# Attention of a window kernel: one step for a pair of patches and four heads, instead of one step per patch

### What is the reference?

```python
C, H, W = (8 images of) 256, 96, 96;  HEADS, WS = 8, 12;  HD = 32;  L = WS * WS      # 144
freq = jnp.abs(dct2(x))                       # -> noise_mask by a 3x3 convolution, batch norm, sigmoids
qkv = (win @ qkv_w.T + qkv_b).reshape(-1, L, 3, HEADS, HD).transpose(2, 0, 3, 1, 4)  # 64 windows an image
q, k, v = (qkv[0], qkv[1], qkv[2])
attn = jnp.einsum('bhld,bhmd->bhlm', q, k) * SCALE
attn = jax.nn.softmax(attn + bias[None], axis=-1)
out = jnp.einsum('bhlm,bhmd->bhld', attn, v)...
out = out @ proj_w.T + proj_b
x_lpe = (conv2d(x, lpe_w, groups=C, pad=1) + lpe_b) * lpe_scale * noise_mask
freq2 = dct2(out_as_image + x_lpe)
gate = jax.nn.sigmoid(5.0 * (jnp.abs(freq2) - freq2.mean(axis=(2, 3), keepdims=True)))
y = batchnorm(conv2d(x + idct2(freq2 * gate), fr_w))
return jax.nn.gelu(y, approximate=False)
```

### What was edited?

A step G now holds both patches of a pair for one group of four heads, so there are 512 steps. It has eight main tiles of scores and one further tile, which holds the 16 left-over queries of both patches and all four heads on all 128 partitions: nine chunks where two steps before had ten. The q and k tiles and the buffer of transposed weights are single instead of double, and the score buffers number three instead of four. The transposes of the main tiles of the two patches go one after the other through the same PSUM bank (bank 5), which ScalarE empties between them; that bank and bank 6 then take the product with V. The eight main score matmuls of step G + 3 stand ahead of the product with V of step G. ScalarE gets two further small copies for each q tile and each first V tile. The frequency stages compute as before, with seven instead of eight buffers of one kind.

```diff
-LC = 5
-NT = NP * 4
+LC = 2 * HG + 1
+FEW = L - 128
+NT = NP * 2
...
-        sp = [carve("a", LC, L) for _ in range(4)]
-        pt = [carve("a", HG + 1, L) for _ in range(2)]
-        rest = [carve("a", LC, 32) for _ in range(4)]
+        sp = [carve("a", LC, L) for _ in range(3)]
+        pt = carve("a", 2, HG, L)
+        ptf = carve("a", L)
+        rest = [carve("a", 2, FEW) for _ in range(3)]
+        early = [carve("a", 2 * HG, FEW) for _ in range(3)]
...
+        psS = [[ps[:, j, L * v:L * v + L] for v in range(2)] for j in range(HG)]
+        psTM = ps[:, 5, :].rearrange("p (h q) -> p h q", h=HG)
+        psTL = ps[:, 4, 0:128]
+        psTR = ps[:, 4, 128:128 + L]
+        psF = ps[:, 4, 128 + L:128 + 2 * L]
+        psO = [ps[:, bank, 0:L] for bank in (5, 6)]
+        psBoth = ps[:, 5:7, 0:L]
+        psRow, psTurn = 3, 4
...
+        chunk_order = [2 * j + v for j in (3, 2, 1, 0) for v in range(2)] + [2 * HG]
+        def few_row(j):
+            return 32 * (HG - 1 - j)
+        def pieces_of(G):
+            P = G // 2
+            if G % 2 == 0:
+                made = [("q", 1, P + 1), ("k", 1, P + 1), ("v", 0, P + 1)]
+            else:
+                made = [("q", 0, P + 2), ("k", 0, P + 2), ("v", 1, P + 1)]
+            return [m for m in made if 0 <= m[2] < NPAIR]
...
@@ GpSimd @@
+                def normalise(X):
+                    g.wait_ge(S["rden_ready"], b * NG64 + X + 1)
+                    i = X % 3
+                    g.tensor_tensor(early[i], sp[i][:, 0:2 * HG, 0:FEW],
+                                    rden[i][:, 0:2 * HG].unsqueeze(2).broadcast_to([128, 2 * HG, FEW]),
+                                    ALU.mult).then_inc(S["norm_done"], 1)
+                    for w in range(2):
+                        last = g.tensor_scalar(rest[i][:, w, :], sp[i][:, 2 * HG, 0:FEW], rden[i][:, 2 * HG:LC],
+                                               side[:, w:w + 1], ALU.mult, ALU.mult)
+                    last.then_inc(S["norm_done"], 1)
+                    g.tensor_tensor(sp[i][:, :, FEW:L], sp[i][:, :, FEW:L],
+                                    rden[i].unsqueeze(2).broadcast_to([128, LC, 128]),
+                                    ALU.mult).then_inc(S["norm_done"], 1)
...
@@ ScalarE @@
+                def pt_out(G, v):
+                    act.wait_ge(S["ptrans"], b * (2 * NG64) + 2 * G + v + 1)
+                    if v == 0 and G:
+                        act.wait_ge(S["av"], b * NG64 + G)
+                    act.activation(pt[:, v, :, 0:128], psTM, ACT.Copy).then_inc(S["pt_a"], 1)
+                def o_out(G):
+                    s, p, hg = G // NT, G % NT // 2, G % 2
+                    act.wait_ge(S["av"], b * NG64 + G + 1)
+                    act.activation(ostrip[s % 2][:, hg, :, 2 * WS * p:2 * WS * (p + 1)].rearrange("p h (v w) -> p v h w", v=2),
+                                   psBoth.rearrange("p v (h w) -> p v h w", w=WS), ACT.Identity,
+                                   bias=qb[:, 4 + hg:5 + hg]).then_inc(S["o_out"], 1)
...
+                def step(G):
+                    s, T = G // NT, G % NT
+                    made = pieces_of(G)
+                    X = G + 2 if G + 2 < NG64 else None
+                    if G:
+                        o_out(G - 1)
+                    if X is not None:
+                        exps(X, 0, 2)
+                    pt_out(G, 0)
+                    if X is not None:
+                        exps(X, 2, 5)
+                    for m in made[:1]:
+                        piece_out(m)
+                    pt_out(G, 1)
+                    if X is not None:
+                        exps(X, 5)
+                    for m in made[1:2]:
+                        piece_out(m)
+                    if s and turn_at(T) is not None:
+                        zt_out(b * NS + s - 1, turn_at(T), psTurn, s * WS - WS)
+                    for m in made[2:]:
+                        piece_out(m)
...
@@ VectorE @@
+                def scores_out(X):
+                    i = X % 3
+                    waits = [(S["scores"], b * NG64 + X + 1)]
+                    if X >= 3:
+                        waits.append((S["ptrans"], b * (2 * NG64) + 2 * (X - 3) + 2))
+                    if X >= 2:
+                        waits.append((S["few_ps"], b * NG64 + X - 1))
+                    wait_apart(v, *waits)
+                    for c in chunk_order:
+                        j, w = (HG, 0) if c == 2 * HG else (c // 2, c % 2)
+                        v.tensor_tensor_reduce(
+                            out=sp[i][:, c, :], in0=psF if j == HG else psS[j][w],
+                            in1=negbias[:, X % 2, j, :], scale=1.0, scalar=BIG, op0=ALU.add, op1=ALU.min,
+                            accum_out=mn[i][:, c:c + 1]).then_inc(S["sb_ready"], 1)
+                def step(G):
+                    s, T = G // NT, G % NT
+                    lpe_step, z_sum = strip(s)
+                    if G + 1 < NG64:
+                        recip(G + 1)
+                    if G + 2 < NG64:
+                        scores_out(G + 2)
+                    pt_out(G)
+                    steps = steps_at(T, s == 0, s == NS - 1)
+                    for at in steps[:2]:
+                        lpe_step(*at)
+                    if s and project_at(T) is not None:
+                        z_sum(b * NS + s - 1, project_at(T), psRow, s - 1)
+                    for at in steps[2:]:
+                        lpe_step(*at)
...
@@ TensorE @@
+                def score(X):
+                    hg = X % 2
+                    for v in range(2):
+                        for j in range(HG):
+                            mmul(psS[j][v], q_sb[32 * j:32 * j + 32, hg, L * v:L * v + 128],
+                                 k_sb[32 * j:32 * j + 32, hg, L * v:L * v + L])
+                def few_score(X):
+                    hg = X % 2
+                    for v in range(2):
+                        for j in range(HG):
+                            at = few_row(j)
+                            last = mmul(psF[at:at + 32], q_sb[32 * j:32 * j + 32, hg, 2 * L + 32 * v:2 * L + 32 * v + 32],
+                                        k_sb[32 * j:32 * j + 32, hg, L * v:L * v + L], start=v == 0, stop=v == 1)
+                    last.then_inc(S["scores"], 1)
+                def transposes(G, v):
+                    for j in range(HG):
+                        last = nc.tensor.transpose(psTM[:, j, :], sp[G % 3][:, 2 * j + v, FEW:L], eye[:])
+                    last.then_inc(S["ptrans"], 1)
+                def side_transposes(G):
+                    nc.tensor.transpose(psTL, sp[G % 3][:, 2 * HG, FEW:L], eye[:])
+                    nc.tensor.transpose(psTR[:, 0:128], early[G % 3].rearrange("p c k -> p (c k)"), eye[:]).then_inc(S["prest"], 1)
+                def few_transposes(X):
+                    wait_apart(pe, (S["norm_done"], b * (3 * NG64) + 3 * X + 2))
+                    for j in range(HG):
+                        at = few_row(j)
+                        last = mmul(psTR[32 * j:32 * j + 32, 128:L], rest[X % 3][at:at + 32].rearrange("p v k -> p (v k)"),
+                                    fold[at:at + 32, :])
+                    last.then_inc(S["few_ps"], 1)
+                def attend(G):
+                    P, hg = G // 2, G % 2
+                    pe.wait_ge(S["pt_a"], b * (2 * NG64) + 2 * G + 2)
+                    pe.wait_ge(S["pt_d"], b * (2 * NG64) + 2 * G + 2)
+                    made_out(("v", 1, P))
+                    for v in range(2):
+                        for j in range(HG):
+                            ch = C * v + 128 * hg + 32 * j
+                            mmul(psO[v][32 * j:32 * j + 32], v_sb[P % 2][:, ch:ch + 32], pt[:, v, j, :],
+                                 start=True, stop=False)
+                def attend_few(G):
+                    P, hg = G // 2, G % 2
+                    for v in range(2):
+                        at = 2 * C + CT * HD * v + HD * hg
+                        for j in range(HG):
+                            few = slice(32 * j, 32 * j + 32)
+                            last = mmul(psO[v][few], v_sb[P % 2][few, at:at + HD], ptf[few, :],
+                                        start=False, stop=True)
+                    last.then_inc(S["av"], 1)
...
+                def step(G):
+                    s, T = G // NT, G % NT
+                    m = b * NS + s - 1
+                    made = pieces_of(G)
+                    X = G + 2 if G + 2 < NG64 else None
+                    Y = G + 3 if G + 3 < NG64 else None
+                    projected = project_at(T) if s else None
+                    turned = turn_at(T) if s else None
+                    for i in made[:1]:
+                        for x in pieces_of(G - 1):
+                            if x[0] == "v":
+                                made_out(x)
+                        piece(i, bank_of(i))
+                    pe.wait_ge(S["norm_done"], b * (3 * NG64) + 3 * G + 3)
```

(115 more changed lines are left out.)

631 lines of the change are left out of this document (244 added, 387 removed).

### What did one profiled run look like?

How to read it: one execution, slowest core, us unless ns; L and a number is a source line. 1 busy time by engine, 2 the same in 40 slices (tenths; PEclk the granted TensorE clock), 3 DMA queues, 4 the chain that set the end, 5 groups by cost and what they waited for, 6 DMA issues and landing times.

```text
span 8107.0 us, 244968 instructions
## 1 busy us (share of the span) xinstructions
PE 7526.3 (93%) x82482; PEld 5508.5 (68%) x82482; DVE 5176.4 (64%) x19138; ACT 5363.0 (66%) x17484; POOL 2786.5 (34%) x3673
## 2 busy tenths in 40 slices
PE   9999999999999999999999999999999999999910
PEld 8998666766676666766676667666776667666710
DVE  4555678468755886478746785687648864787410
ACT  5554787558864886488747785587648864887544
POOL 1111444224432443144323443244324431444200
PEclk9999999999999999999999999999999999999965
DMA  7553000120003000300021101201031003000199
GB/s 125 96 106 77 26 23 23 43 81 31 23 18 99 30 31 20 97 23 30 30 64 47 31 23 34 90 23 32 18 98 32 23 28 94 26 30 16 61 370 408
DMA packets 406185, 523.64 MB, mean 65 GB/s; under 512 B 252704, under 2 KB 355520, under 8 KB 388672
## 3 DMA queue, kind: packets, MB, share of 16 engines
q1 hardware_dynamic: 388864, 431.63, 18.3%
q0 software_dynamic: 16192, 77.49, 2.4%
HBM read 357.10 MB, written 151.95 MB: 63 GB/s over the span
## 4 chain that ended last, share of the span: by engine, by line
PE 91%; DMA 4%; DVE 2%; issue 2%; ACT 1%; SPq 0%; DVEq 0%; POOL 0%; POOLq 0%; ACTq 0%
PE ps L1072 80%; PE ps L1221 5%; DMA AH<-y_scratch 2%; PE ps L1276 2%; PE ps L1218 2%; DMA out<-AH 1%; PE ps L1219 1%; DVE work L868 0%; DVE work L979 0%; DVE xs L914 0%; ACT AH L760 0%; DVE work L776 0%; ACT work L620 0%; DVE work L883 0%; ACT AH L547 0%
## 5 line engine op out<-in xcount | busy, mean ns | idle before, releaser
L620 ACT ACTIVATE work<-work 128x144 f32<-128x144 f32 x5120 | 2042.7, 403 | 19.0 <-DVE work L868 9.9
L1072 PE MATMUL ps<-work 32*32 32x144 f32 (+3 forms) x32902 | 1640.6, 299 | 63.8 <-issue 38.0
L868 DVE CUSTOM_DVE_ANT_0 work<-ps,negbias 128x144 f32<-128x144 f32 x5120 | 1249.4, 303 | 469.0 <-issue 380.5
L914 DVE SCALAR_TENSOR_TENSOR work<-xs,lw,work 128x570 f32<-128x570 f32 (+1 forms) x1920 | 1524.1, 824 | 0.0
L483 POOL TENSOR_TENSOR work<-work 128x80 f32<-128x80 f32 x1024 | 571.7, 558 | 2574.1 <-DVE work L875 2567.2
L1072 PEld LDWEIGHTS ps<-work 32*32 32x32 f32 (+2 forms) x32902 | 901.2, 126 | 606.8 <-issue 539.4
L486 POOL TENSOR_TENSOR work<-work 128x640 f32<-128x640 f32 x1024 | 1295.7, 1265 | 0.0
L1072 PE MATMUL ps<-work,wqkv 128*128 128x288 f32 x4096 | 1271.8, 433 | 7.9 <-DVE work L868 6.4
L620 ACT ACTIVATION_READ_ACCUMULATOR work<-work 128x1 f32 x5120 | 972.8, 190 | 0.0
L1072 PEld LDWEIGHTS ps<-work,wqkv 128*128 128x128 f32 x4096 | 698.1, 190 | 284.2 <-ACT work L608 48.6
L1072 PE MATMUL ps<-dct,AH 96*96 96x97 f32 (+1 forms) x7168 | 779.4, 261 | 9.7 <-ACT AH L547 9.2
(11 more groups left out here) (139 smaller groups left out, 11288.9 us busy)
## 6 DMA issues: line engine op xcount, KB each, us to landing
work<-in_x SPq DMA_DIRECT2D x128, 576.0 KB, 5.2
xs<-in_x SPq DMA_DIRECT2D x64, 1152.0 KB, 5.7
AH<-in_x SPq DMA_DIRECT2D x192, 384.0 KB, 3.4
y_scratch<-AH SPq DMA_DIRECT2D x192, 384.0 KB, 2.6
AH<-y_scratch SPq DMA_DIRECT2D x64, 1152.0 KB, 23.8
out<-AH POOLq DMA_DIRECT2D x64, 1152.0 KB, 17.2
work<-mask_scratch SPq DMA_DIRECT2D x128, 288.0 KB, 3.4
xs<-in_x SPq DMA_DIRECT2D x112, 96.0 KB, 5.7
```

The costliest lines, as they stand in the source:

```text
L620: o = act.activation(sp[t % 4][:, c, :], sp[t % 4][:, c, :], ACT.Exp, scale=-1.0, bias=mn[t % 4][:, c:c + 1], accum_out=den[t % 4][:, c:c ...
L868: v.tensor_tensor_reduce(out=sp[t % 4][:, c, :], in0=psS[c], in1=negbias[:, t % 2, c, :], scale=1.0, scalar=BIG, op0=ALU.add, op1=ALU.min, ...
L914: v.scalar_tensor_tensor(dst[:, ct, :, w0:w1], xs[side][:, ct, y0 + dy:y0 + dy + HS, w0 + dx - 1:w1 + dx - 1], lw[:, ct, tap:tap + 1], dst ...
L1072: return nc.tensor.matmul(o, l, r, start=start, stop=stop)
```

### How fast was the old version?

| | |
|---|---|
| median of 3 runs | 8108.19 us |
| profiled execution, its span | 8108.67 us, 8107.0 us |
| busy over the span: PE, DVE, ACT, POOL | 93%, 64%, 66%, 34% |
| chain that ended last | PE 91%, DMA 4%, DVE 2%, ACT 1% |
| row minimum, DVE L868 | 5120 of 128x144, 1249.4 us |
| exponential, ACT L620 | 5120 of 128x144, 2042.7 us, and 972.8 us for reading the sums |
| copies of the transposes, ACT L628 | 1024 of 128x512, 611.2 us |
| transposes of the main tiles, PE L1221 | 4096 of 128x128, 620.8 us |

### Did it help?

New time over old: 0.975, so faster.

The changed kernel takes 7907.67 us against 8108.46 us: a ratio of 0.975, 95% interval 0.9731 to 0.9769. That is 201 us less where 88 us less had been forecast. The profiled execution took 7902.53 us over a span of 7901.0 us.

A forecast was written before the change was run, and what follows sets the result against it. The prediction took PE to set the pace in the attention, busy 39.98 of 40 us. Savings of 230 us less 143 us of waits left 87 us, giving 8020 us, range 7860 to 8210 us.

The forecast's parts named there:

- The work that TensorE loses: Transposes, tiny matmuls and changes of shape saved on PE: together 0.45 us per new step, 230 us over 512 steps.
- two transposes of 0.11 us and four tiny matmuls per step: Removed from PE per new step: two of twelve 128x128 transposes and four of eight tiny matmuls (0.08 us), 0.30 us.
- fewer changes of tile shape: On PE, tiles of one shape stand sixteen records long instead of eight, halving changes of shape: 0.1 to 0.2 us saved.
- The waits that the single buffers bring: PE's added waits for the shared transposes bank and the k copy: 143 us in all, taken off the 230 us.
- The wait for the one transposes bank: PE waits for ACT's 0.60 us copy between transposes; some 0.7 us open in 22 of 64 steps, 123 us in all.
- The wait for the k copy: With q and k single, the next scores on PE wait for ACT's k copy: 20 us for misses.
- The comparison behind it: ACT's second copy, four exponentials and k copy, 2.7 us, set against about 2.9 us of PE work meanwhile.
- strongest way to the other side: Before the early scores, k copy and row sum each 0.5 us late every step: 256 us instead of 20, 8257 us.

### Why was the prediction wrong?

The direction was right, the size was not: 88 us less had been forecast, 201 us less was measured. Two terms were off, in opposite directions, and the larger error was in the gain.

**The work that TensorE loses was put at 230 us; it was 671 us.** This is the step that failed. The prediction counted two transposes of 0.11 us and four tiny matmuls per step, which is about 0.3 us, and gave 0.1 to 0.2 us to fewer changes of tile shape. The transposes are as counted, 0.22 us a step, 112 us. But all tiled matmuls of two patches (scores, product with V and the small ones) went from 3.05 to 2.13 us, which over the whole kernel is 474 us of busy time. Two things make this up.

- *The small scores now overlap the small products with V.* The change writes the small scores of head j, those of its left-over queries, to partitions 32(3-j) instead of 32j. The prediction did not discuss this and so put it at nothing; it is the main cause of the measured gain, in the sense that the kernel hardly gains without it. With the placement undone the changed kernel takes 8086.97 us instead of 7907.67 us, against 8108 us before, and the group of 32x32 tiles with 144 columns is busy for 614.2 us instead of 428.7 us, 0.36 us a step. Put alone into the kernel before, the placement gives 7929.38 us, 180 us less.
- *Half of the changes of tile shape are gone.* A change costs more than estimated. A kernel with two more of them per step was 214 us slower and its tiled matmuls took 0.36 us longer, so 0.18 us each. Of the eight changes per pair of patches four are gone. Three lie within the tiled matmuls: 0.54 us of the other 0.56 us per step. The fourth, on the way into them, falls to the matmuls beside them.

Outside the tiled matmuls and the transposes some 85 us remain. In 57 us of them the projections of q, k and v, 6144 records of 128x288 and 128x256 in both kernels, got shorter (1828.7 to 1771.5 us). They stand next to the tiled matmuls, so the fourth change fits this, but no run tested it.

The Trainium skill says in "TensorEngine Tiling (Array Packing)", section Key Properties, that tiles operate independently, and that "Changing tiling mode (not just tile) drains the TensorE". The traces fit both: 210 to 216 ns between sets of 144 columns where the shape changes against 102 to 107 ns where it does not, and eight sets of four in 0.61 us instead of 1.00 us once neighbouring sets sit on different tiles.

**The waits that the single buffers bring were put at 143 us; the two named came to 484 us.** The wait for the one transposes bank was sized well: 123 us forecast, 123.6 us measured. The wait for the k copy, ScalarE's copy of the k tile out of PSUM that the next scores need, was put at 20 us and was 360.3 us in 483 waits. The comparison behind it set 2.7 us of ScalarE's work (the second copy of transposes, four exponentials, the k copy) against 2.9 us of TensorE's, and took both to start together. The two lengths were roughly right; the common start was wrong:

```profile
1301.05 0.60 PE L1290 MATMUL ps<-eye,work 128*128 128x128 f32 x4
...
1302.20 0.60 ACT L660 ACTIVATE work<-ps 128x512 f32<-128x512 f32 x1
...
1304.28 0.50 ACT L640 ACTIVATE work<-ps,qb 128x288 f32<-128x288 f32 x1
```

TensorE's second set of transposes begins at 1301.05, and ScalarE, busy without a gap with exponentials and the two q copies, one of them new, comes to its copy only at 1302.20. The k copy ends at 1304.78. By the medians over 488 steps ScalarE starts 1.15 us behind TensorE and needs 2.56 us, so the k copy ends after 3.72 us, where TensorE has 3.24 us of work. Moving that copy ahead of three exponentials gave 7648.89 us, 259 us less.

**The prediction's strongest way to the other side was that the k copy and VectorE's row sum each come 0.5 us late in every step, which would give 8257 us.** The k copy was late by more than that, 0.70 us a step on average. The row sum showed only once the k copy was early, with 100.2 us in all. Yet the kernel was faster, since the gain that the waits were set against was three times the forecast. That the result lay on the forecast side of zero is in part luck: the gain was put 441 us too low and the two waits 341 us too low, and the two errors offset each other.

Together: 671 us less work on TensorE, 464 us more idle time of it (1045 against 581), which leaves 206 us in the profiled spans, 8107.0 to 7901.0 us. Without the reversed placement, but with the k copy, the row sum, the k tile and the q copy moved so that TensorE waits less, the pair step gives 7683.2 us. So both parts of the change are good, and in the version as it was made the pair step's own gain was almost wholly eaten by its waits: without the placement it was 22 us.

### What carries over to other kernels?

With small tiles on TensorE, count the changes of tile shape (0.18 us each here) and look at which tiles of the array neighbouring sets use: a permutation of heads over partitions, which adds no instruction, was worth 180 us in the version before and 179 us in the one after. When a change frees the busiest engine, read next who releases it, and move that copy ahead of work that nobody waits for: the k copy moved ahead of three exponentials and the row sum ahead of two steps of the convolution, a few lines each, took the changed kernel from 7907.67 to 7534.16 us, and two more moves only to 7511.47 us. A wait counts where it stands: where the one for the turned rows fell due between the small products and the small scores, the tiled matmuls took 2.54 us instead of 2.17 us, since their overlap was lost with it.

### What did the runs show of the hardware that was not expected?

- Four 32x32 tiles that repeat the same positions of the array follow the last set after 102 to 107 ns (144 columns, one of the two records of a float32 matmul). Sets on two different diagonals run beside each other: eight sets took 0.61 us, and 1.00 us with both groups on one diagonal. The sets do not start in the order of the program: the last record of the products, which all stand first, started on average 0.11 us ahead of the last record of the scores, against 0.49 us on one diagonal.
- The four small score matmuls read different row groups and write one PSUM bank, in different partitions, and their records start 5 to 8 ns apart. The shared bank did not hold them up: in the kernel before their second set followed after 104 ns, and main scores, which write four banks, followed each other after 102 to 103 ns in the kernel after.
- The second set of 32x128 tiles behind a change of shape comes 206 or 207 ns after the first, its successors 102 to 103 ns after each other. Every kernel whose records were read shows this; what causes it was not tested.
- TensorE's granted clock was 1.00 of full speed, the 2.4 GHz level, in the stretch 1320 to 1360 us before and after, although its busy time there fell from 39.98 to 34.87 us. The waits cost no clock there. At 1360 to 1400 us of the kernel after it was 0.91 with a busy time of 31.98 us; the kernel before has such a stretch too, 0.87 with 33.63 us at 1400 to 1440 us.
